# One scan over four decay rows in place of four scans, in a two-layer recurrent block

### What is the reference?

```python
w = jnp.exp(-jnp.exp(time_decay + jnp.tanh(x5[:, :, 1] @ decay_w1) @ decay_w2))

def step(s, rkvw):
    r_t, k_t, v_t, w_t = rkvw
    a = k_t[:, :, :, None] * v_t[:, :, None, :]
    out = jnp.einsum('bhk,bhkd->bhd', r_t, u * a + s)
    return (a + w_t[:, :, :, None] * s, out)
```

### What does the change do?

The four scans of a group become one scan of 2048 steps over `states`, `wt` and the ring slot, each flattened from 4 rows of 512. The decay `wt` is laid out four times in a row, one buffer where there were two, and column 0 of each row is zero, so the running state is dropped there and replaced by what stands in column 0 of the ring row. GpSimd writes the initial state there, and the spread of v starts at column 1 and is one element shorter. The decay's second Exp moves to a place of its own (`decay`), reads a new buffer `wexp` and writes 2044 columns. To make room in memory, `mw2` (the weights of the mixes) is packed into 2 blocks of rows in place of 5, and the matmuls of the mixes use 32 rows of them in place of 128.

```diff
-        mw2 = sb("mw2", [P, NF, C])
+        mw2 = sb("mw2", [P, 2, C])
...
-        wt = sb("wt", [P, 2, T])
+        wt = sb("wt", [P, VG, T])
+        wexp = sb("wexp", [P, T])
         ring = sb("ring", [P, SLOTS, VG, T])
-        states = sb("states", [P, VG, T + 1])
+        states = sb("states", [P, VG, T])
...
-                            sp.dma_start(ring[:, j % SLOTS, i], spread(c, VG * q + i)).then_inc(vb_in[j % SLOTS].sem, 16)
+                            sp.dma_start(ring[:, j % SLOTS, i, 1:], spread(c, VG * q + i)).then_inc(vb_in[j % SLOTS].sem, 16)
...
             def leave_w(it, of, c):
 
-                leave(it, ("w", c), wt[:, c % 2], ACT.Exp, exp_done, bias=va[:, TDECAY, c:c + 1])
+                if it is not None:
+                    act.wait_ge(w_ready.sem, w_ready.at(of, c))
+                leave(it, ("w", c), wexp[:], ACT.Exp, exp_done, bias=va[:, TDECAY, c:c + 1])
+
+            def decay(of, c):
+
                 act.wait_ge(exp_done.sem, exp_done.at(of, c + 1))
-                nc.scalar.activation(wt[:, c % 2], wt[:, c % 2], ACT.Exp, scale=-1.0).then_inc(w_ready.sem, 1)
+                act.wait_ge(scan_done.sem, scan_done.at(of, GROUPS * c))
+                nc.scalar.activation(wt[:, :, 1:], wexp[:, 0:T - 1].rearrange("p (a t) -> p a t", a=1).broadcast_to([P, VG, T - 1]),
+                                     ACT.Exp, scale=-1.0).then_inc(w_ready.sem, 1)
...
                     leave_tile(it, "r", 1, rt, r_ready)
                     ffn_key(it, 3)
 
+                    decay(it, 1)
                     raw(it, 0)
...
                     leave_gate(it, 0)
 
+                    decay(it, 2)
                     raw(it, 1)
...
                     leave_gate(it, 2)
 
+                    decay(it, 3)
                     raw(it, 2)
...
                     leave_w(it, it + 1, 0)
+                    decay(it + 1, 0)
...
                 if j == 0:
                     pool.wait_ge(s0_ready.sem, s0_ready.at(it, 1))
-                pool.wait_ge(rs_ready.sem, rs_ready.at(it, 2 * j))
+                pool.wait_ge(vb_in[j % SLOTS].sem, vb_in[j % SLOTS].at(it, (j // SLOTS + 1) * VG * 16))
                 pass_gate(pool)
-                nc.gpsimd.tensor_copy(states[:, :, 0], srow[:, c, VG * q:VG * q + VG]).then_inc(column_ready.sem, 1)
+                nc.gpsimd.tensor_copy(ring[:, j % SLOTS, :, 0], srow[:, c, VG * q:VG * q + VG]).then_inc(column_ready.sem, 1)
...
                 for i in range(2):
-                    part = ring[:, s, 2 * i:2 * i + 2]
-                    nc.vector.tensor_tensor(part, part, kt[:, h:h + 1].broadcast_to([P, 2, T]),
+                    part = ring[:, s, 2 * i:2 * i + 2, 1:]
+                    nc.vector.tensor_tensor(part, part, kt[:, h:h + 1, 0:T - 1].broadcast_to([P, 2, T - 1]),
                                             ALU.mult).then_inc(kv_done.sem, 1)
                 if q == 0:
                     dve.wait_ge(w_ready.sem, w_ready.at(it, c + 1))
                 if j > 0:
                     dve.wait_ge(rs_ready.sem, rs_ready.at(it, 2 * j))
-                for i in range(VG):
-                    dve.wait_ge(kv_done.sem, kv_done.at(it, 2 * j + i // 2 + 1))
-                    nc.vector.tensor_tensor_scan(states[:, i, 1:], wt[:, h], ring[:, s, i],
-                                                 srow[:, c, VG * q + i:VG * q + i + 1],
-                                                 ALU.mult, ALU.add).then_inc(scan_done.sem, 1)
+                else:
+                    dve.wait_ge(xr2_ready.sem, xr2_ready.at(it, 0))
+                dve.wait_ge(column_ready.sem, column_ready.at(it, j + 1))
+                dve.wait_ge(kv_done.sem, kv_done.at(it, 2 * j + 2))
+                nc.vector.tensor_tensor_scan(states[:].rearrange("p a t -> p (a t)"), wt[:].rearrange("p a t -> p (a t)"),
+                                             ring[:, s].rearrange("p a t -> p (a t)"), 0.0,
+                                             ALU.mult, ALU.add).then_inc(scan_done.sem, 1)
                 if q == 0:
                     dve.wait_ge(r_ready.sem, r_ready.at(it, c + 1))
                     nc.vector.tensor_tensor(rk[:], rt[:, h], kt[:, h], ALU.mult).then_inc(rk_ready.sem, 1)
-                dve.wait_ge(column_ready.sem, column_ready.at(it, j + 1))
+                dve.wait_ge(scan_done.sem, scan_done.at(it, j + 1))
                 for i in range(2):
-                    dve.wait_ge(scan_done.sem, scan_done.at(it, VG * j + 2 * i + 2))
-                    nc.vector.tensor_tensor(ring[:, s, 2 * i:2 * i + 2], states[:, 2 * i:2 * i + 2, 0:T],
+                    nc.vector.tensor_tensor(ring[:, s, 2 * i:2 * i + 2], states[:, 2 * i:2 * i + 2],
                                             rt[:, h:h + 1].broadcast_to([P, 2, T]), ALU.mult).then_inc(rs_ready.sem, 1)
...
-                    filled_side(nc.tensor.matmul(side_bank(MIXES[i])[:], mw2[:, f, P * c:P * (c + 1)],
-                                                 (hid2 if f == BG else hid)[:], start=True, stop=True), MIXES[i])
+                    if f == BG:
+                        ins = nc.tensor.matmul(side_bank(MIXES[i])[:], mw2[DD:DD + DM, 1, P * c:P * (c + 1)], hid2[DD:DD + DM],
+                                               start=True, stop=True)
+                    else:
+                        ins = nc.tensor.matmul(side_bank(MIXES[i])[:], mw2[DM * f:DM * (f + 1), 0, P * c:P * (c + 1)],
+                                               hid[DM * f:DM * (f + 1)], start=True, stop=True)
+                    filled_side(ins, MIXES[i])
```

More of the change, by code:

```diff
@@ L136, in build @@
         xc = ya
-        sxc = states[:, :, 1:]
+        sxc = states
         xk2 = gate
@@ L189, in build @@
         kv_done = flag("kv_done", NGROUP * 2)
-        scan_done = flag("scan_done", NGROUP * VG)
+        scan_done = flag("scan_done", NGROUP)
         rs_ready = flag("rs_ready", NGROUP * 2, primed=1)
@@ L267, in spread @@
             step = rows.ap[0][0]
-            return bass.AP(rows.tensor, rows.offset + (Q * (v % VG) + v // VG) * step, [[GROUPS * step, P // S], [0, S], [1, T]])
+            return bass.AP(rows.tensor, rows.offset + (Q * (v % VG) + v // VG) * step, [[GROUPS * step, P // S], [0, S], [1, T - 1]])
         block = ctx.enter_context(nc.Block())
@@ L445, in _ @@
             leave_w(None, 0, 0)
+            decay(0, 0)
             leave_tile(None, "v", 0, vt, v_ready)
@@ L510, in _ @@
                     leave_w(it, it + 1, 0)
+                    decay(it + 1, 0)
                     act.wait_ge(rs_ready.sem, rs_ready.at(it, 2 * NGROUP))
+                    act.wait_ge(column_ready.sem, column_ready.at(it, NGROUP))
                     nc.scalar.copy(srow[:], st0[:, bass.ds((b + 1) % B, 1)][:, 0]).then_inc(s0_ready.sem, 1)
@@ L555, in column @@
                     pool.wait_ge(s0_ready.sem, s0_ready.at(it, 1))
-                pool.wait_ge(rs_ready.sem, rs_ready.at(it, 2 * j))
+                pool.wait_ge(vb_in[j % SLOTS].sem, vb_in[j % SLOTS].at(it, (j // SLOTS + 1) * VG * 16))
                 pass_gate(pool)
-                nc.gpsimd.tensor_copy(states[:, :, 0], srow[:, c, VG * q:VG * q + VG]).then_inc(column_ready.sem, 1)
+                nc.gpsimd.tensor_copy(ring[:, j % SLOTS, :, 0], srow[:, c, VG * q:VG * q + VG]).then_inc(column_ready.sem, 1)
             root(0, 0)
             with pool.Fori(0, LAYERS * B) as it:
-                for j in range(3 * GROUPS + 1):
+                for j in range(NGROUP - 1):
                     column(it, j)
                 root(it + 1, 0)
-                for j in range(3 * GROUPS + 1, NGROUP):
-                    column(it, j)
+                column(it, NGROUP - 1)
                 root(it, 1)
@@ L708, in _ @@
             nc.vector.memset(hid2[DD + DM:], 0.0).then_inc(zeros_ready.sem, 1)
+            nc.vector.memset(wt[:, :, 0], 0.0).then_inc(zeros_ready.sem, 1)
             nc.vector.memset(gate[:], 0.0).then_inc(xk2_ready.sem, 1)
@@ L719, in _ @@
                     it = layer * B + b
-                    dve.wait_ge(s0_ready.sem, s0_ready.at(it, 1))
                     for c in range(CT):
@@ L946, in _ @@
             mixes(0, CT + 3, 2 * CT + 2)
-            pe.wait_ge(zeros_ready.sem, 1)
+            pe.wait_ge(zeros_ready.sem, 2)
             project_w(None, 0, 0)
@@ L1072, in program @@
         "x": [B, T, C], "weights_a": [LAYERS, P, 4, CT, C], "weights_f": [LAYERS, P, 4, CT, C],
-        "maa_w1": [LAYERS, P, CT, NF * DM], "maa_w2": [LAYERS, P, NF, C], "decay_w1": [LAYERS, P, CT, DD],
+        "maa_w1": [LAYERS, P, CT, NF * DM], "maa_w2": [LAYERS, P, 2, C], "decay_w1": [LAYERS, P, CT, DD],
         "decay_w2": [LAYERS, P, C], "vectors_a": [LAYERS, P, NVA, CT], "vectors_f": [LAYERS, P, NVF, CT],
@@ L1147, in maa_out @@
         w = a[names][branches]
-        laid = np.zeros((P, NF, C), w.dtype)
+        laid = np.zeros((P, 2, C), w.dtype)
         for f in range(NF):
             lo = DM * f if f < NF - 1 else DD
```

(2 more changed lines are left out.)

### What did one profiled run look like?

How to read it: one execution, slowest core, us unless ns; L and a number is a source line. 1 busy time by engine, 2 the same in 40 slices (tenths; PEclk the granted TensorE clock), 3 DMA queues, 4 the chain that set the end, 5 groups by cost and what they waited for, 6 DMA issues and landing times.

```text
span 1900.4 us, 16154 instructions
## 1 busy us (share of the span) xinstructions
PE 1592.4 (84%) x4418; PEld 627.8 (33%) x4418; DVE 1734.9 (91%) x1966; ACT 544.0 (29%) x755; POOL 218.4 (11%) x168
## 2 busy tenths in 40 slices
PE   5898797887888888986989879788888888888699
PEld 2233342333333333332333334223333333333233
DVE  5999989999899988999889997999889999899982
ACT  2032231423223321332313223142223333132231
POOL 0011101110011100110001110111001110012000
PEclk9899898998999998998989989899899889898799
DMA  7355223551345413456135523455135641455611
GB/s 296 107 141 144 74 82 104 145 145 55 89 128 146 124 44 97 124 156 207 66 106 137 145 66 95 109 142 140 44 91 131 152 113 44 108 136 146 206 44 45
DMA packets 94593, 222.16 MB, mean 117 GB/s; under 512 B 7328, under 2 KB 7840, under 8 KB 88096
## 3 DMA queue, kind: packets, MB, share of 16 engines
q1 hardware_dynamic: 80144, 190.25, 36.3%
q10 hardware_dynamic: 14400, 31.46, 5.2%
HBM read 78.03 MB, written 12.58 MB: 48 GB/s over the span
## 4 chain that ended last, share of the span: by engine, by line
DVE 46%; issue 30%; PE 20%; DMA 2%; DVEq 1%; ACT 1%; SPq 0%; POOL 0%; ACTq 0%; POOLq 0%
DVE states L658 17%; DVE ring L667 10%; DVE ring L650 7%; PE work L810 5%; PE pbonus L885 4%; PE py L885 3%; PE py L895 2%; PE work L819 1%; DVE stats L694 1%; DVE stats L761 1%; DVE xr L685 1%; DVE rt L606 1%; PE py L918 1%; DVE xres L758 1%; DMA mw<-in_maa_w 1%
## 5 line engine op out<-in xcount | busy, mean ns | idle before, releaser
L658 DVE TENSOR_TENSOR_SCAN states<-wt,srow,ring 128x512 f32<-128x512 f32 x512 | 614.5, 1260 | 0.0
L650 DVE TENSOR_TENSOR ring<-ring,kt 128x1024 f32<-128x1024 f32 x256 | 300.7, 1214 | 30.9 <-issue 30.9
L558 POOL COPY states<-srow 128x4 f32<-128x4 f32 x128 | 190.3, 1487 | 1197.7 <-DVE ring L667 1195.0
L918 PE MATMUL py<-ring,cst 128*32 128x512 f32 x1024 | 166.7, 728 | 182.8 <-DVE ring L667 182.6
L667 DVE TENSOR_TENSOR ring<-states,rt 128x1024 f32<-128x1024 f32 x256 | 298.9, 1207 | 0.0
L810 PE MATMUL work<-xa,wa 128*128 128x512 f32 x264 | 145.1, 699 | 3.1 <-DVE xa L612 3.1
L810 PE MATMUL work<-mix_v,wa 128*128 128x512 f32 x264 | 123.6, 612 | 0.2 <-DVE mix_v L612 0.2
L810 PE MATMUL work<-mix_k,wa 128*128 128x512 f32 x264 | 122.3, 606 | 0.2 <-DVE mix_k L612 0.2
L819 PE MATMUL work<-wf,ya 128*128 128x512 f32 x256 | 119.8, 617 | 0.0
L819 PE MATMUL work<-wf,kk 128*128 128x512 f32 x256 | 117.6, 603 | 0.0
L918 PEld LDWEIGHTS py<-ring,cst 128*32 128x32 f32 x1024 | 21.4, 115 | 290.4 <-DVE ring L667 266.9
(11 more groups left out here) (112 smaller groups left out, 1906.6 us busy)
## 6 DMA issues: line engine op xcount, KB each, us to landing
ring<-vt SPq DMA_DIRECT2D x512, 256.0 KB
wf<-in_weights_f SPq DMA_DIRECT2D x35, 1024.0 KB, 9.8
wa<-in_weights_a SPq DMA_DIRECT2D x12, 1024.0 KB, 12.7
mix_k<-out ACTq DMA_DIRECT2D x8, 1024.0 KB, 11.5
out<-xres ACTq DMA_DIRECT2D x8, 1024.0 KB, 4.3
xres<-out ACTq DMA_DIRECT2D x8, 1024.0 KB, 5.2
mw<-in_maa_w SPq DMA_DIRECT2D x3, 1280.0 KB, 7.6
mix_k<-in_x ACTq DMA_DIRECT2D x1, 1024.0 KB, 6.5
```

Of the source, the lines that this page charges most:

```text
L558: nc.gpsimd.tensor_copy(states[:, :, 0], srow[:, c, VG * q:VG * q + VG]).then_inc(column_ready.sem, 1)
L650: nc.vector.tensor_tensor(part, part, kt[:, h:h + 1].broadcast_to([P, 2, T]), ALU.mult).then_inc(kv_done.sem, 1)
L658: nc.vector.tensor_tensor_scan(states[:, i, 1:], wt[:, h], ring[:, s, i], srow[:, c, VG * q + i:VG * q + i + 1], ALU.mult, ALU.add).then_i ...
L918: ins = nc.tensor.matmul(py[c % 2][Q * i:Q * (i + 1), :], cst[:, REDUCE, Q * q:Q * (q + 1)], ring[:, j % SLOTS, i], start=q == 0, stop=q = ...
```

### How fast was the old version?

| | before |
|---|---|
| time, median of 2 runs | 1903.55 us (1902.73 to 1904.36) |
| profiled execution, span | 1900.4 us |
| VectorE busy | 1734.9 us (91%) |
| TensorE matmul busy | 1592.4 us (84%) |
| ScalarE busy | 544.0 us (29%) |
| GpSimd busy | 218.4 us (11%) |
| the 512 scans, VectorE | 614.5 us |
| the 256 products with k, VectorE | 300.7 us |
| the 256 products with r, VectorE | 298.9 us |
| idle before the products with k | 30.9 us in 6 waits |

### What happened to the run time?

The kernel now needs 2.1% more time.

The changed kernel takes 1943.78 us (median of 2 runs, 1938.42 to 1949.13) against 1903.55 us: 1.0211 times the time before, 95% interval 1.0179 to 1.0243. It is slower beyond the noise; whether by more than 2% is not settled, since the interval holds 1.02. The profiled execution is the faster of the two, 1938.42 us, with a span of 1936.6 us.

A forecast was written before the change was run, and what follows sets the result against it. VectorE was taken to bound the kernel through the recurrence: 1903.5 us, less 47 for the single scan, plus 40 for dependent starts and 3 for a late decay, gave 1899.5 us, no change; predicted 1899 us, range 1870 to 1930 us.

The forecast's parts named there:

- VectorE bounds the kernel where the change acts: In the recurrence VectorE runs group after group without idle time, so its own sequence per group counts, 128 times.
- The way to slower that it named: 0.23 us at 256 dependent starts (59 us), only 37 us saved, ScalarE 1.5 us late in 24 columns (36 us): 1962 us.
- One long scan saves 37 to 58 us: VectorE's recurrence: three of four scan starts go, 4.72 us per group becomes 4.27 to 4.43 us, say 47 us in all.
- Two dependent starts in a group: VectorE's recurrence: scan waits for second product, products with r for the scan; 0.18 us on 128 and 96 starts, 40 us.
- The decay is 0.4 us late in the third column: ScalarE's Exp of four rows ends at 815.7 against the scan at 815.28; 0.4 us in each of 8 passes, 3 us.
- The column copies and the shorter transfers hide: GpSimd's column copies start a group early and should hide, as should transfers one element shorter; no time added.

### Why was the prediction wrong?

The forecast was no change: 1899 us, 1870 to 1930 us. The time was 1943.8 us.

**The main cause.** The mixes are terms that VectorE builds between two recurrences from TensorE's products. The change packs the mix weights to make room for the wide decay, and with them the mix matmuls work on 32 rows of TensorE's array in place of 128. In the stage between two recurrences TensorE sets the pace, and there its granted clock fell from 0.94 to 1.00 down to 0.74 to 0.91 (0.5 stands for 1.2 GHz, 1.0 for 2.4 GHz), so VectorE waited 154.8 us for the mixes in place of 59.6 us. With the packing alone in the old kernel the time was 1999.8 us, 96 us more; the changed kernel with 128-row mixes and nothing else altered took 1840.9 us, 103 us less than with 32 rows (its mixes add up branches, so it computes something else with the same number and order of instructions). Undoing and doing the one part agree.

**How much of it is the clock.** Over the seven full stages between two recurrences TensorE is busy 412.6 us in the changed kernel and 318.1 us with 128 rows, 94 us apart. Busy time times granted clock, an estimate of what the same work takes at the full clock, is 319 and 308 us. So about 11 us is more work and about 83 us is the clock. The first fits the rows at full clock: a narrow mix takes 0.95 us and a wide one 0.86 us, and 140 times 0.09 us is 13 us. The stages themselves are 422.3 and 335.6 us, 87 us apart, as some of the added work fills time in which TensorE was idle; the rest of the difference between the two kernels lies ahead of the first recurrence and behind the last.

In a run where a wide matmul stood ahead of each narrow one the clock was at full in five of the seven stages, with as many narrow mixes as in the changed kernel. A run that pays for a better clock with extra work and ends faster was tried with 512, 256 and 128 columns, and none ended faster (2008.0, 1976.8 and 1996.4 us), as TensorE has almost no free time in that stage (412.6 of 422.3 us busy). So the share of the clock is read from rows and not from a run that wins it back.

From 697.1 to 717.5 us of the changed kernel TensorE had work throughout (narrow mixes and wide matmuls in turn, then matmuls of 128 rows by 32 columns), and the granted clock was 0.50; in the kernel before, with wide mixes in the same place, it was at full clock by 688.6 us, 6.5 us after the stage's first matmul. The Trainium skill (TensorE: Matmul & The Clock Gate, What's actually happening) says that "the default state is throttled, and activity releases the throttle"; if activity is taken as having work, the trace of the changed kernel does not agree. That the number of rows makes the difference is shown by the runs that changed only the rows; how it does so is not shown by any run here.

**The step that failed.** The prediction held that VectorE bounds the kernel where the change acts, and built its sum from VectorE's own sequence in the recurrence alone. But the change acts in the stage between two recurrences, too, where TensorE sets the pace. The narrow matmuls of the mixes were in the diff and had no term in it, although VectorE already waited about 60 us for these very matmuls before. This one term was 95 us. The way to slower that it named (dependent starts at 0.23 us, ScalarE late in 24 columns) was another one, and neither happened.

**A second missing term, on the other side.** The profile before showed 36 us of stops of about 5 us, with no releaser, on VectorE at the start of seven of the eight passes. They were left out of the sum, and the change removed them, because the loop body of a pass shrank from 435 to 340 VectorE instructions. (The first pass, which no jump back precedes, has no such stop.) When semaphore increments were added to the 128-row kernel until the body had 436, the seven stops came back (38.6 us, and 3.7 us of short ones beside them), the instruction queue went from 8 to 43 packets, and the time rose by 44 us. The Trainium skill (Runtime: NRT & Kernel Launch, Instruction fetch mechanics) says that a taken branch whose target is no longer loaded forces a fetch by DMA first; the packets and the stops of 4.9 to 5.7 us agree.

**The terms that were forecast.**
- One long scan saves 37 to 58 us: right. 4.72 us became 4.34 us, 49 us over 128 groups.
- Two dependent starts in a group cost 0.18 us each, 40 us: right in kind, too large. They cost 0.12 us, 27 us.
- The decay is 0.4 us late in the third column: no. The four rows of Exp take 1.91 us and not the 2.5 us reckoned, and the scan found its decay ready.
- The column copies and the shorter transfers hide: right, VectorE waits for neither.

Together the recurrence gained 24.5 us where 4 us were forecast for it (about 20 us by the shorter sequence and 4 us by shorter waits for ScalarE, for which there was no term), the stops gave 36 us, and the narrow mixes took 95 us: 35 us slower, against 36.2 us between the two spans. The two terms that the sum lacked partly cancel: without the 36 us of stops that went away, the forecast would have missed by about 80 us in place of 44 us.

### What carries over to other kernels?

Price every edit in a diff, the ones that only make room too: a smaller weight layout that narrows a matmul can cost more than the main edit gains, if that matmul's stage is paced by TensorE. Read the granted clock of that stage, not only the mean of the kernel; a matmul that does the same work on fewer rows is no cheaper (0.95 us against 0.86 us for a mix here), and the stages with such matmuls were granted a lower clock. Short stops with no releaser at the start of a loop are a term of their own: look at the instruction queue's packets and at the length of the loop body.

### What did the runs show of the hardware?

- A 32-row and a 128-row matmul of 512 columns in float32 cost nearly the same at the same clock (0.95 and 0.86 us for a mix), but with narrow mixes the clock of a stage with TensorE busy nearly throughout was 0.74 to 0.92, with wide ones 0.94 to 1.00, and with a wide one beside each narrow one 0.91 to 1.00.
- A loop of 435 or 436 instructions on VectorE stopped 4.9 to 5.7 us at the start of each pass but the first, with 43 instruction packets; one of 340 did not stop, with 8 or 9.
- A scan of 2048 steps takes 4.34 us and four of 512 take 4.72 us; a VectorE instruction that needs the one just ahead starts 0.12 us later than an independent one in this sequence.
